# Dividing the probabilities by their row sums ahead of the turn, and adding two heads' outputs in one PSUM bank

## The chip, the cores and the metric

The kernel runs on one core of a Trainium2 chip. The metric is the device time of one execution in microseconds; the median of three runs stands for a kernel.

## What is computed

A transformer block: causal attention, a mixture-of-experts network, a second attention with low-rank queries and keys (latent attention), and the same expert network again, each behind a layer norm and added to x (4 batches of 512 tokens, width 512, float32). The change lies in the second attention, 16 heads of width 128:

```python
q = (hidden_states @ Wqa @ Wqb)            # per head: 64 plain columns, 64 rotated
c_kv, k_pe = split(hidden_states @ Wkva)   # 128 latent columns, 64 rotated
k_nope, v = split(c_kv @ Wkvb)             # per head
scores = einsum('bhqd,bhkd->bhqk', q_full, k_full) * scale
probs = softmax(where(causal, scores, min), axis=-1)
attn = einsum('bhqk,bhkd->bhqd', probs, v)
x = x + transpose(attn) @ Wo
```

## The kernel before

Every float32 operand of TensorE is split into a high part (rounded) and a low part (the rest); `product` (L72 to L76) makes three matmuls, high x high, high x low, low x high. ScalarE writes the high parts (a Copy into a rounded tile), VectorE or GpSimd the low ones (a subtraction).

The second attention works through eight pairs of heads (`over_pairs`: pair 0 and pair 7 unrolled, the six between in a loop of the engines). A pair has eight steps, batch b = 0 to 3 and in each the even and the odd head; step s = 8p + 2b + odd. Each engine has its own queue in the order of the code and is held by semaphores alone. In step s, three (head, batch) units are in flight: unit s is projected, unit u = s-1 goes through scores, softmax and probabilities times values, and unit v = s-2 gets its output projection. The order on TensorE (`mla_tensor`, step): `scores(u)` (12 matmuls in four query tiles of 128, with 256, 256, 384 and 512 keys, waiting for q_lo and k_lo), `project_q(s)` (9 matmuls), output tiles 0 and 1 of v (6), `turn(u)` (10 transposes of the probabilities `s`, L840, which waits until all four tiles are ready), `project_keys` in even steps (3, tiles called arena and w), `combine` in batch 0 (3: values' weight times output weight, into bank 3), output tiles 2 and 3 of v (6), `times_v(u)` (12, waiting for pt_lo). TensorE's outputs of tile t go to bank 6 + t % 2 and wait until the tile two before is added to x.

ScalarE (`mla_scalar`): four Exps with row sums (L968), `qf` (L986, the plain half of q), splits of the next weights (L951), pt_hi in three parts (L974), k_hi (L998), q_hi (L1002), after a combine wo_hi (L1009), o_hi (L1018) after times_v, and in even steps v_hi (L1021). VectorE (`mla_vector`): waits for all four score tiles, reciprocal of the row sums of v (L1071), four masks with row maxima (L1042), the rotation of q (L1231 to L1233), two adds to x (L1050, out = bank * inv + x, which divides by the row sum), pt_lo (L1056), k_lo, two more adds, wo_lo, o_lo (all L1060). GpSimd (`mla_gpsimd`): the rotation's sum into qf (L1120), which q_hi waits for; q_lo (L1130); v_lo (L1138); low parts of the weights (L958). SyncE loads the weights of the next pair.

In the last pair VectorE also does the layer norm statistics of batches 0 and 1 for the expert network (`mid`), and their norm tiles are woven into the last steps; the expert network starts behind the last outputs.

## Time and profile before

| | us |
|---|---|
| median of 3 runs | 2442.58 |
| lowest and highest | 2440.74, 2443.0 |
| the profiled execution (span) | 2440.7 |
| its own time, with what lies around the span | 2440.74 |
| second attention, first to last Exp | 1462.3 to 2148.5 |

In the timeline rows the first number is the start in us from the span's start, the second the duration; x10 is a run of ten instructions merged in one row; in brackets stands the engine's idle time before the instruction and what released it. PE is TensorE's matmuls, PEld its weight loads, DVE VectorE, ACT ScalarE, POOL GpSimd. Matmuls overlap, so the distance of two starts says more than a duration. A tile's name is that of its buffer: hq is used for q, v and o here, and xT for the keys.

### The profile page before, as it was taken

To read this page: it belongs to the slowest core of one execution; us is meant where nothing else is said; L and a number is where in the kernel's file an instruction comes from. 1 tells how busy PE (TensorE), PEld (TensorE's weight loads), DVE (VectorE), ACT (ScalarE), POOL (GpSimd) and SP (SyncE) were. 2 spreads that over 40 slices of the span, in tenths; PEclk is the share of its full clock that TensorE was granted. 3 is DMA by queue.
4 is the path that set the end of the run, shared out by engine and by line. 5 is a ranking of instruction groups with operands and counts; after the bars stand their busy time and mean duration, and the time that the engine had idled before them with its cause. 6 is when DMAs were issued, how large, how long until landed. Compare 5 with 4: busy or idle time off the path is not lost. (4 is left out here: it accounts for less than half of the span.)

```text
span 2440.7 us, 40753 instructions
## 1 busy us (share of the span) xinstructions
PE 2306.0 (94%) x12966; PEld 1979.7 (81%) x12966; DVE 1661.4 (68%) x3852; ACT 1120.8 (46%) x2649; POOL 611.0 (25%) x497
## 2 busy tenths in 40 slices
PE   6999999999999999978999779999999999889997
PEld 5889898989898988856788558888888888767886
DVE  7555555564655554577666748998998999975666
ACT  3444444343434443443333435665666566542334
POOL 1111111110111111135121323333333333234223
PEclk9999999999999999989999889999999999999998
DMA  4524333334242424224885200000000000017866
GB/s 167 180 93 141 132 109 136 132 104 168 92 179 92 154 104 143 105 86 184 295 284 189 77 19 1 19 19 0 18 18 18 0 18 18 18 53 272 278 237 233
DMA packets 101006, 279.83 MB, mean 115 GB/s; under 512 B 8840, under 2 KB 11272, under 8 KB 95264
## 3 DMA queue, kind: packets, MB, share of 16 engines
q1 hardware_dynamic: 80032, 222.81, 25.9%
q0 software_dynamic: 11360, 37.76, 4.0%
q10 hardware_dynamic: 9504, 17.85, 2.2%
q8 instruction: 62, 1.02, 0.2%
q14 instruction: 48, 0.39, 0.1%
HBM read 133.40 MB, written 144.98 MB: 114 GB/s over the span
## 5 line engine op out<-in xcount | busy, mean ns | idle before, releaser
L74 PE MATMUL bank<-xT_hi,w_hi 128*128 128x512 f32 x864 | 349.7, 405 | 18.6 <-POOL w_lo L700 5.7
L76 PE MATMUL bank<-xT_hi,w_lo 128*128 128x512 f32 x864 | 343.3, 397 | 0.0
L75 PE MATMUL bank<-xT_lo,w_hi 128*128 128x512 f32 x864 | 343.3, 397 | 0.0
L619 DVE TENSOR_TENSOR hq_lo<-bank,hq_hi 128x512 fp32r<-128x512 f32 (+1 forms) x256 | 157.1, 624 | 251.5 <-ACT hq_hi L555 104.7
L609 DVE SCALAR_TENSOR_TENSOR x<-bank,inv,x 128x512 f32<-128x512 f32 x256 | 182.0, 748 | 170.6 <-PE bank L76 170.6
L74 PE MATMUL bank<-wo_hi,hq_hi 128*128 128x512 f32 x576 | 232.3, 403 | 15.3 <-DVE x L1050 13.7
L75 PE MATMUL bank<-wo_lo,hq_hi 128*128 128x512 f32 x576 | 226.7, 393 | 0.0
L76 PE MATMUL bank<-wo_hi,hq_lo 128*128 128x512 f32 x576 | 226.5, 393 | 0.0
L74 PEld LDWEIGHTS bank<-xT_hi,w_hi 128*128 128x128 f32 x864 | 166.2, 192 | 54.8 <-DVE xT_lo L178 9.8
L76 PEld LDWEIGHTS bank<-xT_hi,w_lo 128*128 128x128 f32 x864 | 165.5, 192 | 35.6
L75 PEld LDWEIGHTS bank<-xT_lo,w_hi 128*128 128x128 f32 x864 | 165.8, 192 | 33.9
L1199 POOL TENSOR_TENSOR arena<-raw,arena 128x1024 fp32r<-128x1024 f32 x24 | 57.9, 2413 | 527.5 <-ACT arena L1188 509.2
L968 ACT ACTIVATE s<-s,top 128x128 f32<-128x128 f32 (+3 forms) x256 | 140.9, 552 | 95.7 <-DVE top L1042 95.5
L1050 DVE SCALAR_TENSOR_TENSOR x<-bank,inv,x 128x512 f32<-128x512 f32 x256 | 179.9, 743 | 3.4 <-PE bank L76 0.4
L497 ACT ACTIVATE s<-s,top 128x128 f32<-128x128 f32 (+3 forms) x256 | 141.1, 553 | 75.0 <-DVE top L601 75.0
L1120 POOL TENSOR_TENSOR qf<-ra,rb 64x512 f32<-64x512 f32 x64 | 82.4, 1288 | 337.4 <-DVE rb L1233 334.5
L563 ACT ACTIVATE hq_hi<-bank 128x512 fp32r<-128x512 f32 x64 | 38.2, 597 | 256.7 <-PE bank L76 256.7
L74 PEld LDWEIGHTS bank<-wo_hi,hq_hi 128*128 128x128 f32 x576 | 108.6, 188 | 54.4 <-DVE x L1050 27.3
L76 PEld LDWEIGHTS bank<-wo_hi,hq_lo 128*128 128x128 f32 x576 | 108.5, 188 | 23.9
L76 PE MATMUL bank<-pt_hi,hq_lo 128*128 128x256 f32 (+2 forms) x384 | 124.7, 325 | 0.0
L75 PE MATMUL bank<-pt_lo,hq_hi 128*128 128x256 f32 (+2 forms) x384 | 124.4, 324 | 0.0
L74 PE MATMUL bank<-pt_hi,hq_hi 128*128 128x256 f32 (+2 forms) x384 | 124.3, 324 | 0.0
(297 smaller groups left out, 6309.4 us busy)
## 6 DMA issues: line engine op xcount, KB each, us to landing
sorted_x<-blank SPq DMA_DIRECT2D x48, 1584.0 KB, 10.9
arena<-split_w SPq DMA_DIRECT2D x32, 1024.0 KB, 5.9
split_w<-arena SPq DMA_DIRECT2D x48, 512.0 KB, 3.0
raw<-dram_wr SPq DMA_DIRECT2D x24, 512.0 KB, 5.9
w_raw<-dram_wa SPq DMA_DIRECT2D x16, 512.0 KB, 3.8
arrived<-routed_y SPq DMA_DIRECT2D x8, 1024.0 KB, 8.2
w_raw<-dram_wb SPq DMA_DIRECT2D x8, 768.0 KB, 4.4
row_pt_hi<-sorted_x ACTq DMA_DIRECT2D x22, 264.0 KB, 4.2
```

The source lines that it names most:

```text
L74: nc.tensor.matmul(out, hi, mov_hi, start=first, stop=False)
L75: nc.tensor.matmul(out, hi, mov_lo, start=False, stop=False)
L76: return nc.tensor.matmul(out, lo, mov_hi, start=False, stop=last)
L497: nc.scalar.activation(at, at, ACT.Exp, bias=m.top[:, b, t:t + 1], scale=-1.0, accum_out=m.rowsum[:, b, t:t + 1]).then_inc(a.probs_ready, 1)
L563: nc.scalar.activation(m.o[HI][:, :], m.bank[5][:, :], ACT.Copy).then_inc(a.o_hi, 1)
L609: nc.vector.scalar_tensor_tensor(out=xt, in0=m.bank[6 + t % 2][:, :], scalar=m.inv[:, b, t:t + 1], in1=xt, op0=ALU.mult, op1=ALU.add).then ...
L619: return nc.vector.tensor_tensor(out, bank, hi.bitcast(F32), ALU.subtract).then_inc(done, 1)
L968: nc.scalar.activation(at, at, ACT.Exp, bias=m.top[:, odd, t:t + 1], scale=-1.0, accum_out=m.rowsum[:, odd, t:t + 1]).then_inc(a.probs_rea ...
L1050: nc.vector.scalar_tensor_tensor(out=xt, in0=m.bank[6 + t % 2][:, :], scalar=m.inv[:, odd, t:t + 1], in1=xt, op0=ALU.mult, op1=ALU.add).th ...
L1120: nc.gpsimd.tensor_tensor(m.qf[HALF:P, :], m.ra[HALF:P, :], m.rb[HALF:P, :], ALU.add).then_inc(a.rope_added, 1)
L1199: nc.gpsimd.tensor_tensor(m.raw_lo, m.raw, m.prep_hi_t.bitcast(F32), ALU.subtract).then_inc(m.prep_lo, 2)
```

## The change

The output of a head is no longer scaled when it is added. VectorE makes the reciprocals of the row sums right after the masks, in two halves (`invert`), and ScalarE multiplies the four tiles of `s` by them in place (a Copy with a scale from a tile) after the four Exps; `turn` waits for these. VectorE starts the first two masks after two score tiles instead of four; the two waits are carried by a one-column memset (`tick`).

As nothing differs any more between the heads of a pair in a batch, the outputs are made once for both: `output(w, ...)` adds both heads' products for a tile in one bank (6 matmuls), for w = 4p + b. Each step has two such tiles: an odd step tiles 0 and 1 of the batch before, an even step tiles 2 and 3 of the batch before that; and VectorE adds each with a plain `tensor_tensor`. The o tiles of four batches are kept in `m.os` (m.o, m.k, vw2, b2). `project_keys` now stands ahead of `turn`; only one output tile stands ahead of it instead of two. The combines move from batch 0 to batch 1, into banks 6 and 7; in the odd step of batch 1 the combine stands ahead of the turn and both output tiles behind it. ScalarE's `joined` (wo_hi) and VectorE's `join` (wo_lo) go with them, and weight part 3 too. After the last step four tiles of both heads are left (24 matmuls instead of 12).

```diff
@@ -819,6 +819,11 @@
+def pair_out(w):
+
+    return 2 * (w % 2)
+
+
 def mla_tensor(nc, pe, m, a, input_ready, after=nothing):
@@ -854,24 +859,25 @@
-    def output(v, odd, tiles):
-        if tiles[0] == 0:
-            pe.wait_ge(a.o_lo, v + 1)
-        for t in tiles:
-            ge(pe, a.y_added, NT * v + t - 1)
-            at = slice(t * P, t * P + P)
-            product(nc, m.bank[6 + t % 2][:, :], m.o[HI][:, at], m.o[LO][:, at],
-                    m.wo[HI][:, odd, :], m.wo[LO][:, odd, :], True, True).then_inc(a.y_done, 1)
+    def output(w, bw, t, p):
+
+        if t == 0:
+            pe.wait_ge(a.o_lo, 2 * w + 2)
+            if bw == 0:
+                pe.wait_ge(a.wo_lo, 2 * p + 2)
+        ge(pe, a.y_added, NT * w + t - 1)
+        at = slice(t * P, t * P + P)
+        for odd in range(2):
+            hi, lo = m.os[pair_out(bw) + odd]
+            last = product(nc, m.bank[6 + t % 2][:, :], hi[:, at], lo[:, at],
+                           m.wo[HI][:, odd, :], m.wo[LO][:, odd, :], odd == 0, odd == 1)
+        last.then_inc(a.y_done, 1)
     def project_q(s, p, b, odd):
         if b == 0:
             pe.wait_ge(a.w_lo, 4 * p + (3 if odd else 1))
         ge(pe, a.nope_out, s)
         ge(pe, a.rope_out, s)
-        if b == 0 and odd:
-            pe.wait_ge(a.wo_lo, 2 * p + 1)
-        if b == 1 and not odd:
-            pe.wait_ge(a.wo_lo, 2 * p + 2)
         for k in range(KQ):
@@ -884,50 +890,55 @@
-    def combine(s, p, odd):
+    def combine(p, odd):
         pe.wait_ge(a.w_lo, 4 * p + (4 if odd else 2))
-        pe.wait_ge(a.nope_out, s + 1)
-        pe.wait_ge(a.rope_out, s + 1)
-        product(nc, m.bank[3][:, :], m.w[HI][:, 896:1024], m.w[LO][:, 896:1024],
+        ge(pe, a.y_added, 4 * NT * p - 1 + odd)
+        product(nc, m.bank[6 + odd][:, :], m.w[HI][:, 896:1024], m.w[LO][:, 896:1024],
                 m.w[HI][:, 1024:1536], m.w[LO][:, 1024:1536], True, True).then_inc(a.combined, 1)
     def step(p, b, odd, n1, n2, new=True):
         s = 8 * p + 2 * b + odd
-        u, v = s - 1, s - 2
+        u = s - 1
         bu = b if odd else (b - 1) % B
+        w, bw, first = (4 * p + b - 1, (b - 1) % B, 0) if odd else (4 * p + b - 2, (b - 2) % B, 2)
+        joins = new and b == 1
         if first_pair(p) and not odd:
             input_ready(b)
         if n1:
             scores(u, bu)
         if new:
             project_q(s, p, b, odd)
-        if n2:
-            if b == 1:
-                pe.wait_ge(a.wo_lo, 2 * p + odd + 1)
-            output(v, odd, (0, 1))
+        if joins and odd:
+            combine(p, 1)
+        if n2 and not (joins and odd):
+            output(w, bw, first, p)
+        if new and not odd:
+            project_keys(s, b)
         if n1:
             turn(u)
-        if new and not odd:
-            project_keys(s, b)
-        if new and b == 0:
-            combine(s, p, odd)
+        if n2 and joins and odd:
+            output(w, bw, first, p)
         if n2:
-            output(v, odd, (2, 3))
+            output(w, bw, first + 1, p)
+        if joins and not odd:
+            combine(p, 0)
         if n1:
             times_v(u, 4 * p + b + odd)
     def steps(p):
         for b in range(B):
             for odd in range(2):
-                step(p, b, odd, b + odd > 0 or not first_pair(p), b > 0 or not first_pair(p))
+                begun = not first_pair(p)
+                step(p, b, odd, b + odd > 0 or begun, b >= (1 if odd else 2) or begun)
     over_pairs(pe, steps)
     after(0)
     step(PAIRS, 0, 0, True, True, new=False)
     after(1)
-    step(PAIRS, 0, 1, False, True, new=False)
+    for t in range(NT):
+        output(B * PAIRS - 1, B - 1, t, PAIRS - 1)
@@ -966,12 +977,26 @@
             nc.scalar.activation(at, at, ACT.Exp, bias=m.top[:, odd, t:t + 1], scale=-1.0,
-                                 accum_out=m.rowsum[:, odd, t:t + 1]).then_inc(a.probs_ready, 1)
+                                 accum_out=m.rowsum[:, odd, t:t + 1]).then_inc(a.exp_done, 1)
+        for t in range(NT):
+            if t % 2 == 0:
+                act.wait_ge(a.inverted, 2 * u + t // 2 + 1)
+            at = m.s[:, S_AT[t]:S_AT[t] + (t + 1) * P]
+            nc.scalar.activation(at, at, ACT.Copy, scale=m.inv[:, odd, t:t + 1]).then_inc(a.probs_ready, 1)
     def probs_hi(u):
         for g, (dst, n, src) in enumerate(((0, 512, 0), (512, 384, 1), (1024, 384, 2))):
             act.wait_ge(a.pt_done, 3 * u + g + 1)
             nc.scalar.activation(m.pt_hi[:, dst:dst + n], m.bank[src][:, 0:n], ACT.Copy).then_inc(a.pt_hi, 1)
+
+    def joined(p, odd):
+        act.wait_ge(a.combined, 2 * p + odd + 1)
+        if first_pair(p):
+            free(1)
+        else:
+            act.wait_ge(a.y_done, 4 * NT * p)
+        nc.scalar.activation(m.wo[HI][:, one(odd), :], m.bank[6 + odd][:, :].rearrange("p (a n) -> p a n", a=1),
+                             ACT.Copy).then_inc(a.wo_hi, 1)
@@ -988,6 +1013,8 @@
                 split_pair(nc, act, m, a, p, 2)
+            if b == 1 and odd:
+                joined(p, 1)
         if n1:
@@ -1000,22 +1027,16 @@
             nc.scalar.activation(m.q[HI][:, :], m.qf[:, :], ACT.Copy).then_inc(a.q_hi, 1)
-            if b == 0:
-                act.wait_ge(a.combined, 2 * p + odd + 1)
-                if first_pair(p):
-                    free(1)
-                else:
-                    act.wait_ge(a.y_done, 32 * p + 4 * odd - 4)
-                nc.scalar.activation(m.wo[HI][:, one(odd), :], m.bank[3][:, :].rearrange("p (a n) -> p a n", a=1),
-                                     ACT.Copy).then_inc(a.wo_hi, 1)
-                if not odd:
-                    split_pair(nc, act, m, a, p, 3)
+            if b == 1 and not odd:
+                joined(p, 0)
+                split_pair(nc, act, m, a, p, 3)
             if ahead:
                 split_pair(nc, act, m, a, p + 1, 1)
         if n1:
             act.wait_ge(a.av_done, u + 1)
-            ge(act, a.y_done, 4 * u)
-            nc.scalar.activation(m.o[HI][:, :], m.bank[5][:, :], ACT.Copy).then_inc(a.o_hi, 1)
+            w, slot = (4 * p + b, 0) if odd else (4 * p + b - 1, 1)
+            ge(act, a.y_done, NT * (w - 1))
+            nc.scalar.activation(m.os[pair_out(b if odd else (b - 1) % B) + slot][HI], m.bank[5][:, :], ACT.Copy).then_inc(a.o_hi, 1)
         if new and not odd:
@@ -1037,18 +1058,25 @@
         for t in range(NT):
+            if t % 2 == 0:
+                dve.wait_ge(a.scores_done, NT * u + t + 2)
+                nc.vector.memset(m.tick[:, t // 2:t // 2 + 1], 0.0)
             out, _ = scores_of(m, t)
             n = (t + 1) * P
             nc.vector.tensor_tensor_reduce(
                 out=m.s[:, S_AT[t]:S_AT[t] + n], in0=out[:, 0:n], in1=m.mask[:, S - n:S], scale=-SCALE,
                 scalar=FLT_MAX, op0=ALU.add, op1=ALU.min, accum_out=m.top[:, odd, t:t + 1]).then_inc(a.masked, 1)
-    def add_output(v, b, odd, tiles):
-        for t in tiles:
-            dve.wait_ge(a.y_done, NT * v + t + 1)
-            xt = m.x[:, b * NT + t, :]
-            nc.vector.scalar_tensor_tensor(out=xt, in0=m.bank[6 + t % 2][:, :], scalar=m.inv[:, odd, t:t + 1],
-                                           in1=xt, op0=ALU.mult, op1=ALU.add).then_inc(a.y_added, 1)
+    def invert(u, odd):
+        for half in range(2):
+            dve.wait_ge(a.exp_done, NT * u + 2 * half + 2)
+            at = (slice(None), odd, slice(2 * half, 2 * half + 2))
+            nc.vector.reciprocal(m.inv[at], m.rowsum[at]).then_inc(a.inverted, 1)
+
+    def add_output(w, bw, t):
+        dve.wait_ge(a.y_done, NT * w + t + 1)
+        xt = m.x[:, bw * NT + t, :]
+        nc.vector.tensor_tensor(xt, m.bank[6 + t % 2][:, :], xt, ALU.add).then_inc(a.y_added, 1)
@@ -1059,51 +1087,59 @@
+    def join(p, odd):
+        dve.wait_ge(a.wo_hi, 2 * p + odd + 1)
+        flat = m.bank[6 + odd][:, :].rearrange("p (a n) -> p a n", a=1)
+        rest(m.wo[LO][:, one(odd), :], flat, m.wo[HI][:, one(odd), :], a.wo_lo)
+
     def step(p, b, odd, n1, n2, new=True, mid=None):
         s = 8 * p + 2 * b + odd
-        u, v, bv = s - 1, s - 2, (b - 1) % B
+        u = s - 1
+        w, bw, first = (4 * p + b - 1, (b - 1) % B, 0) if odd else (4 * p + b - 2, (b - 2) % B, 2)
         if mid:
-            dve.wait_ge(a.y_added, NT * (s - 2))
             mid()
         if n1:
-            dve.wait_ge(a.scores_done, NT * (u + 1))
-        if n2:
-            nc.vector.reciprocal(m.inv[:, odd, :], m.rowsum[:, odd, :]).then_inc(a.inverted, 1)
-        if n1:
             mask_and_max(u, 1 - odd)
+            invert(u, 1 - odd)
         if new:
             dve.wait_ge(a.proj_done, s + 1)
             ge(dve, a.rope_added, s)
             rotate(nc, m, m.bank[3]).then_inc(a.rope_out, 1)
+        if new and b == 1 and odd:
+            join(p, 1)
         if n2:
-            dve.wait_ge(a.inverted, v + 1)
-            add_output(v, bv, odd, (0, 1))
+            add_output(w, bw, first)
         if n1:
             probs_lo(u)
         if new:
             dve.wait_ge(a.k_hi, s + 1)
             rest(m.xT[LO][0:HALF, b, KQ, :], m.bank[4][HALF * odd:HALF * odd + HALF, :], m.xT[HI][0:HALF, b, KQ, :], a.k_lo)
         if n2:
-            add_output(v, bv, odd, (2, 3))
-        if new and b == 0:
-            dve.wait_ge(a.wo_hi, 2 * p + odd + 1)
-            flat = m.bank[3][:, :].rearrange("p (a n) -> p a n", a=1)
-            rest(m.wo[LO][:, one(odd), :], flat, m.wo[HI][:, one(odd), :], a.wo_lo)
+            add_output(w, bw, first + 1)
+        if new and b == 1 and not odd:
+            join(p, 0)
         if n1:
             dve.wait_ge(a.o_hi, u + 1)
-            rest(m.o[LO][:, :], m.bank[5][:, :], m.o[HI][:, :], a.o_lo)
+            hi, lo = m.os[pair_out(b if odd else (b - 1) % B) + (0 if odd else 1)]
+            rest(lo, m.bank[5][:, :], hi, a.o_lo)
+
+    def measured(p, odd):
+        dve.wait_ge(a.y_added, NT * (4 * p + odd + 1))
+        mid(odd)
     def steps(p):
         for b in range(B):
             for odd in range(2):
-                step(p, b, odd, b + odd > 0 or not first_pair(p), b > 0 or not first_pair(p),
-                     mid=(lambda: mid(odd)) if last_pair(p) and b == B - 1 else None)
+                begun = not first_pair(p)
+                step(p, b, odd, b + odd > 0 or begun, b >= (1 if odd else 2) or begun,
+                     mid=(lambda: measured(p, odd)) if last_pair(p) and b == B - 1 else None)
     over_pairs(dve, steps)
     after(0)
     step(PAIRS, 0, 0, True, True, new=False, mid=late)
     after(1)
-    step(PAIRS, 0, 1, False, True, new=False)
+    for t in range(NT):
+        add_output(B * PAIRS - 1, B - 1, t)
@@ -1115,8 +1151,8 @@
                 ge(pool, a.v_lo, 4 * p + b + odd)
-                if b == 0:
-                    pool.wait_ge(a.w_lo, 4 * p + (4 if odd else 2))
+                if (b, odd) in ((0, 0), (1, 1)):
+                    pool.wait_ge(a.w_lo, 4 * p + 2 + 2 * odd)
                 nc.gpsimd.tensor_tensor(m.qf[HALF:P, :], m.ra[HALF:P, :], m.rb[HALF:P, :],
@@ -1129,14 +1165,14 @@
                                         ALU.subtract).then_inc(a.q_lo, 1)
-                if b == 0 and not odd:
-                    rest_pair(nc, pool, m, a, p, 3)
                 if ahead:
                     rest_pair(nc, pool, m, a, p + 1, 1)
                 if not odd:
                     pool.wait_ge(a.v_hi, 4 * p + b + 1)
                     nc.gpsimd.tensor_tensor(m.v[LO][:, :], m.ctok[:, b, :], m.v[HI][:, :].bitcast(F32),
                                             ALU.subtract).then_inc(a.v_lo, 1)
+                if b == 1 and not odd:
+                    rest_pair(nc, pool, m, a, p, 3)
...
@@ -1791,10 +1827,12 @@
     logits(1)
+    if L:
+        act.wait_ge(a.y_done, a.outputs - NT)
     hidden(0, 1)
     norm_root_scalar(nc, act, m, n, r, 3)
     norm_tile(2, 0)
-    act.wait_ge(a.y_done, NT * B * H)
+    act.wait_ge(a.y_done, a.outputs)
     hidden(1, 0)
...
@@ -2355,10 +2395,12 @@
         m.b1 = sb("b1", [P, SHARED, KH])
-        m.bias = sb("bias", [P, KH])
-        m.b2 = sb("b2", [P, 2, D])
+        m.tick = sb("tick", [P, 2])
+        m.b2 = plain("b2", [P, 2, D])
         m.vw_raw = m.ctok[:, 2:4, :]
         m.vw2 = pair("vw2", [P, ROW])
+        spare_out = [full(f"pair_out_{n}", "b2", slice(i * D, (i + 1) * D), F32R)[:, :] for i, n in enumerate(("hi", "lo"))]
+        m.os = [m.o, m.k, [t[:, 0:D] for t in m.vw2], spare_out]
         m.lt = [m.w_raw[0:2 * E, 1024:1536], m.xn[0:2 * E, 0, :]]
...
```

## Rows read from the trace of the kernel before

**Rows 1.** The page, busy time of each engine, share of the span and instructions

```profile
PE 2306.0 (94%) x12966; PEld 1979.7 (81%) x12966; DVE 1661.4 (68%) x3852; ACT 1120.8 (46%) x2649; POOL 611.0 (25%) x497
```

**Rows 2.** One window of the loop: length, busy time by engine, granted clock, DMA

```profile
1600.00:1700.00 100.00, 98.42 (x541) 84.36 (x539) 90.36 (x204) 62.45 (x157) 35.13 (x28) 1.00 0.03 11
```

**Rows 3.** Waits from 1500 to 2100 us: who waited for whom, us, times, longest

```profile
PEld bank L74 <- DVE x L1050: 23.0, 49, 0.8
```

**Rows 4.** Timeline of TensorE, an even and an odd step: start us, us, instruction

```profile
1770.13 0.39 PE L74 MATMUL bank<-xT_hi,w_hi 128*128 128x512 f32 x1
...
1773.56 1.25 PE L840 MATMUL bank<-ident,s 128*128 128x128 f32 x10
1774.57 0.48 PE L74 MATMUL bank<-arena,w_hi 128*128 128x512 f32 x1
...
1775.34 0.49 PE L74 MATMUL bank<-wo_hi,hq_hi 128*128 128x512 f32 x1
...
1778.76 0.28 PE L74 MATMUL bank<-xT_hi,hq_hi 128*128 128x256 f32 x1
...
1780.70 0.39 PE L74 MATMUL bank<-xT_hi,w_hi 128*128 128x512 f32 x1
...
1784.13 1.25 PE L840 MATMUL bank<-ident,s 128*128 128x128 f32 x10
1785.91 0.50 PE L74 MATMUL bank<-wo_hi,hq_hi 128*128 128x512 f32 x1 [0.53 <-DVE x L1050]
```

**Rows 5.** Timeline of VectorE: four of the reciprocals that head the steps

```profile
1706.28 0.18 DVE L1071 RECIPROCAL inv<-rowsum 128x4 f32<-128x4 f32 x1 [0.61 <-PE bank L76]
...
1717.43 0.18 DVE L1071 RECIPROCAL inv<-rowsum 128x4 f32<-128x4 f32 x1 [0.62 <-PE bank L76]
...
1728.02 0.18 DVE L1071 RECIPROCAL inv<-rowsum 128x4 f32<-128x4 f32 x1
...
1791.48 0.18 DVE L1071 RECIPROCAL inv<-rowsum 128x4 f32<-128x4 f32 x1 [0.62 <-PE bank L76]
```

**Rows 6.** Timeline of VectorE in the odd step: reciprocal and start of the rotation

```profile
1780.90 0.18 DVE L1071 RECIPROCAL inv<-rowsum 128x4 f32<-128x4 f32 x1 [0.62 <-PE bank L76]
...
1782.97 0.69 DVE L1231 TENSOR_TENSOR ra<-bank,raw 64x512 f32<-64x512 f32 x1 [0.27 <-PE bank L76]
```

**Rows 7.** Timeline of ScalarE: q_hi in the even step, last Exp in the odd

```profile
1776.04 0.62 ACT L1002 ACTIVATE hq_hi<-qf 128x512 fp32r<-128x512 f32 x1
...
1782.80 0.71 ACT L968 ACTIVATE s<-s,top 128x512 f32<-128x512 f32 x1
...
1783.50 0.57 ACT L986 ACTIVATE qf<-bank 64x512 f32<-64x512 f32 x1
```

**Rows 8.** Groups by line: busy us, mean ns of one, idle before, releaser

```profile
L968 ACT ACTIVATE s<-s,top 128x128 f32<-128x128 f32 (+3 forms) x256 | 140.9, 552 | 95.7 <-DVE top L1042 95.5
...
L1050 DVE SCALAR_TENSOR_TENSOR x<-bank,inv,x 128x512 f32<-128x512 f32 x256 | 179.9, 743 | 3.4 <-PE bank L76 0.4
...
L1002 ACT ACTIVATE hq_hi<-qf 128x512 fp32r<-128x512 f32 x64 | 39.7, 621 | 2.9 <-POOL qf L1120 2.9
...
L2011 ACT ACTIVATE arrived<-arrived,g 128x512 f32<-128x512 f32 x16 | 10.0, 708 | 0.0
```

**Rows 9.** Timeline of GpSimd and TensorE, second step of the first pair

```profile
1468.62 1.28 POOL L1130 TENSOR_TENSOR hq_lo<-qf,hq_hi 128x512 fp32r<-128x512 f32 x1 [0.80 <-ACT hq_hi L1002]
...
1470.15 0.36 PE L74 MATMUL bank<-xT_hi,hq_hi 128*128 128x256 f32 x1 [0.65 <-POOL hq_lo L1130]
```

**Rows 10.** Timeline of TensorE, the end of the loop

```profile
2133.24 1.31 PE L840 MATMUL bank<-ident,s 128*128 128x128 f32 x10 [2.87 <-ACT s L968]
...
2135.27 0.80 PE L74 MATMUL bank<-wo_hi,hq_hi 128*128 128x512 f32 x1 [0.71 <-DVE x L1050]
...
2149.40 1.31 PE L840 MATMUL bank<-ident,s 128*128 128x128 f32 x10 [1.59 <-ACT s L968]
...
2160.57 0.50 PE L74 MATMUL bank<-wo_hi,hq_hi 128*128 128x512 f32 x1 [0.90 <-DVE x L1050]
```

More of the change, by code:

```diff
@@ L1654, in ffn_tensor @@
     up(0, 0, 0)
-    pe.wait_ge(a.y_added, NT * B * H)
+    pe.wait_ge(a.y_added, a.outputs)
     turn_logits(0)
@@ L2121, in ffn_sync @@
     load_split(sp, ws, 2 * E, whole, [t[:, 0:1024] for t in m.w], f.w1_in)
-    sp.wait_ge(a.y_done, NT * B * H)
+    sp.wait_ge(a.y_done, a.outputs)
     load_split(sp, ws, 2 * E + 1, whole, m.wo1, f.w2_in)
@@ L2203, in __init__ @@
         self.projections = 1 if mla else 2
+        self.outputs = NT * B * (PAIRS if mla else H)
         self.parts = 2
@@ L2210, in __init__ @@
             self.rope_added = sem("rope_added")
+            self.exp_done = sem("exp_done")
         else:
```

## The prediction

> **What bounds the kernel now.** I read the busy shares and the slices of the page first, then the second attention by windows, then its waits, then one step of the loop engine by engine. TensorE is 94% busy over the span [rows 1]; inside the loop it is at 98%, VectorE at 90%, ScalarE at 62%, and the granted clock is the full 2.4 GHz level [rows 2]. So TensorE sets the pace, and what can be won are its gaps. Between 1500 and 2100 us they have one name: the weight load of L74 waits for VectorE's add to x, L1050, 23.0 us in 49 waits [rows 3].
>
> The loop has eight steps for a pair of heads (batch b = 0 to 3, even and odd head). T0 is the time at which TensorE has issued the last score matmul and goes on to project_q. In the even step that begins at 1770.13 the turn of the probabilities starts at T0+3.43, the keys at +4.44, the second half of the outputs at +5.21, the next scores at +8.63, and the next T0 comes at +10.57 (1780.70). In the odd step the turn starts at +3.43 too; there are no keys, but the outputs start only at +5.21, after a wait of 0.53 for L1050, so that scores and T0 come as late as in the even step [rows 4]. So an odd step with 0.7 us less work takes as long as an even one: VectorE's adds pace it. Over a pair the reciprocals at the head of the steps lie at 1706.28, 1717.43, 1728.02 and 1791.48: 11.15, 10.59 and six steps of 10.58 us, 85.2 in all [rows 5]. With the gaps taken out: even 1.94 (scores) + 2.07 (project_q) + 1.36 + 1.01 (turn) + 0.77 (keys) + 1.37 + 1.93 (times_v) = 10.45, odd 9.7, two combines of 0.70: 82.0 to 82.2. Some 3.0 us a pair, 24 us in eight, is all that a relief of VectorE alone could give.
>
> **What goes.** A step has four adds of 0.743 us [rows 8], in all 2.97; after, it has two plain adds, which I price at the 0.69 of a two-input VectorE operation on a PSUM tile (the rotation's, [rows 6]). That frees 1.5 us a step; two waits by memset and a second reciprocal take 0.2 to 0.3 back. Output tiles are now two steps apart on a bank, so the wait on L1050 goes. TensorE's matmul count stays: 4 tiles x 2 heads x 3 products are the same 24, in one accumulation.
>
> **What comes, and where it lies.** Two things are put ahead of the turn: the divides, and in even steps the keys (0.77).
>
> The chain to the turn, before: the last scores are seen at T0+0.20 (reciprocal, 1780.90), the four masks are through at +2.00 (0.27 before 1782.97), last Exp from +2.10 to its read-out at +2.90 [rows 6, 7]; the turn at +3.43 had 0.5 us to spare. After: the first two masks run before T0 (VectorE is free by then, its last operation of a step ends some 0.4 us before). The tick, priced 0.08 (a memset of one column is in no row; the bounds are 0 and the 0.18 of the small reciprocal), ends at +0.28; masks 2 and 3, somewhat over 1.1 of the 1.7 that four took from +0.30, end at +1.46; the last Exp starts at +1.50, and the next ScalarE operation can follow 0.70 later, +2.20 (1782.80 to 1783.50). So splitting the wait gains 0.6 us. Then four divides. A Copy with a scale read from a tile, 128x512 float32 in SBUF, took 0.708 us (L2011) against 0.621 for a plain Copy (L1002), and just as long as the Exp of that size, 0.708 [rows 8]. I therefore price all four by the Exps of L968: mean 0.552, together 2.21 (about 0.41, 0.50, 0.60, 0.71), less 0.1 at each of three joints (Exp and read-out, 0.71 and 0.19, took 0.70 up to the start of the next operation, 0.1 a joint [rows 7]): 1.93 us; by the plain Copy it would be 1.55. The reciprocals fit inside it (exp read out at +2.30, reciprocal 0.18, needed by the third divide at about +2.9). Ready at +4.13, turn at **+4.18**. TensorE has work up to +3.43 in odd steps and +4.2 in even ones: odd steps stall 0.75, even ones hardly.
>
> Who waits for the later turn: pt_hi on ScalarE, behind it k_hi and q_hi, then q_lo on GpSimd, then the next scores. From the turn to the end of q_hi are 3.10 us (1773.56 to 1776.66 [rows 4, 7]), then 0.07 and 1.30 of q_lo. Where a score matmul waited for q_lo it came 0.25 after it (1469.90 to 1470.15, [rows 9]) and its phase was 0.07 longer. I take 0.15: scores 4.62 after the turn, T0+8.80, next T0 at **+10.80**. TensorE's own work after the turn is 4.31 in either step, so it waits 0.2 to 0.3 there. The old slack (5.20 from turn to scores) is what hid this chain; in odd steps the adds' wait gave it, in even ones the keys, which now stand ahead of the turn. qf, also behind the divides, ends before pt_hi starts. The rotation starts 0.15 later behind the second reciprocal: it costs nothing, except in the odd step of batch 3, where part 0 of the weights sits on GpSimd between the rotation's sum and q_lo: there q_hi too is pushed 0.15 by the split on ScalarE, 10.95.
>
> The combines move from batch 0 to batch 1. Even, batch 0: 11.15 becomes 10.80. Even, batch 1: 4.2 + 1.01 + 1.37 + 0.70 + 1.93 + 1.94 = 11.2. **Odd, batch 1** is the dear one. Its cover ahead of the turn is project_q and a combine, 2.77, so the turn at 4.18 means 1.4 idle; it ends at 5.25. The first output now needs wo_lo: ScalarE makes wo_hi behind divides and qf (4.51 to 5.10), VectorE subtracts to 5.8. Outputs 5.9 to 8.7. VectorE's add waits for the first output (7.5), and probs_lo is queued behind it: first part at 8.85, times_v 8.9 to 10.9, T0 at 12.9. That is 2.3 over the 10.57 of before.
>
> A pair: 5 x 10.80 + 10.95 + 11.2 + 12.9 = 89.05, **3.85 more** than 85.2. The first pair has no outputs yet in two steps; I count 7.75 pairs: +30.
>
> **The end.** In the last three turns VectorE comes late from norm work, so the split wait gains nothing and the divides stand bare: the last two, at 2133.24 and 2149.40, had TensorE idle 2.87 and 1.59 before them [rows 10], and the one ahead of them is like the first of these; each comes 1.9 later. In the first two about half is given back, since afterwards TensorE waited for adds that are now fewer. The last outputs are 24 matmuls, 5.5 us, instead of 12 in 4.0 (12 x 0.228 and restarts, 3.1, with a gap of 0.90 [rows 10]). Together +1 +1 +1.9 +1.5 = +5.4. The expert network begins behind it and I pass this on whole. The moves on SP's and GpSimd's queues (part 3 of the weights behind v_lo) push the second combine by 0.2 us, inside a stall.
>
> Sum: 2440.7 (span, and 2440.74 the profiled execution's time, the lowest of three) + 30 + 5.4 = 2476. The median of the runs is 1.8 higher; I leave the number at 2476.
>
> **Rivals.**
> 1. TensorE paces it (faster). If turn to q_lo were hidden and the divides fitted in the 0.5 us of old slack plus the 0.6 gained, all of the 3.0 a pair comes: -24 + 5 = 2422. It decides by one point: divides under 1.2 us in odd steps and q_lo within 4.3 of the turn. The row of L2011 alone, 0.708 for one of four, and 4.47 from turn to q_lo speak against it. With the divides free but the q chain as it is, a pair comes near 86, about no change (2445).
> 2. Divides at the plain Copy's price: each odd step 0.38 shorter, 4 x 8 x 0.38 = 12, and the end 1: 2463.
> 3. The stalls of batch 1, odd, don't stack (wo_hi early, only the turn's 0.7 stays): 1.6 x 8 = 13 less, 2463.
> 4. The clock falls in that step. Rows: after a gap of 1.59 ten transposes still took 1.31, and after 0.90 a matmul took 0.50; after 2.87, and 0.71 more, an output matmul took 0.80, and six like it cost some 1.4 us more than at the higher clock: the level of 1.2 GHz [rows 10]. The gap of 1.4 plus 0.65 lies between. In every pair: 8 x 1.4 = +11, 2487.
> By the Trainium skill, "TensorE: Matmul & The Clock Gate", section "HAM oscillation — how this bites in real kernels", waits inside a loop can throttle the clock again in every pass. The trace agrees where the gap was 2.87 us, and not where it was 1.59; by the rule the time would be rival 4's.
> 5. The adds aren't the pace now, so freeing VectorE changes nothing: the wait on L1050 and the equal length of odd and even steps speak against it, and it would only leave the costs (2490 and more).
>
> **Chances.** Forecast 0.50; rival 1 with its half case 0.14; 2 and 3 0.12 each; 4 0.08; 5 0.04. Low end 2450, below rivals 2 and 3 and what both give together; high end 2492, with GpSimd's 0.25 in place of 0.15 in every step (+6) and the clock. What measurement can tell from no change is 0.2%, 4.9 us. Faster 0.09, same 0.07, slower 0.84.
>
> **What would show it.** Right: reciprocal pairs per step, no wait on the add; in odd steps the turn at T0+4.2 with TensorE waiting for the divide; scores waiting for q_lo; T0 to T0 10.8; batch 1 odd near 12.9, with VectorE's add waiting ahead of pt_lo; ScalarE's busy share up to about 75% of the loop. Wrong: divides of 0.62 or less, steps of 10.3, scores that start as soon as times_v is issued, or wo_lo ready before the turn ends.

## The result and the profile after

| | before | after |
|---|---|---|
| median, us | 2442.59 | 2494.95 |
| lowest and highest | 2440.74, 2443.0 | 2492.32, 2496.54 |
| span of the profiled execution | 2440.7 | 2494.7 |
| ratio, 95% interval | | 1.0214 [1.0201, 1.0226] |

The change costs 52.4 us. The forecast was 2476 with a range up to 2492: the direction is right, the size is not. The page, the window that answers to [rows 2], the waits that answer to [rows 3] (who waited for whom, us, times, longest), and the groups that answer to [rows 8]:

```profile
PE 2333.9 (94%) x12966; PEld 1990.9 (80%) x12966; DVE 1587.2 (64%) x3916; ACT 1235.3 (50%) x2905; POOL 610.3 (24%) x497
```

```profile
1600.00:1700.00 100.00, 94.76 (x509) 79.80 (x508) 75.17 (x198) 72.92 (x179) 33.73 (x26) 1.00 0.04 12
```

```profile
DVE inv L1074 <- ACT s L979: 53.8, 57, 2.2
...
PEld bank L845 <- ACT s L985: 44.1, 53, 2.8
```

```profile
L979 ACT ACTIVATE s<-s,top 128x128 f32<-128x128 f32 (+3 forms) x256 | 142.6, 558 | 67.9 <-DVE top L1066 57.1 <-issue 8.1
L985 ACT ACTIVATE s<-s,inv 128x128 f32<-128x128 f32 (+3 forms) x256 | 122.0, 547 | 0.0
...
L1079 DVE TENSOR_TENSOR x<-bank,x 128x512 f32<-128x512 f32 x128 | 88.1, 688 | 24.2 <-PE bank L76 21.6
```

VectorE is relieved (90% to 75% in the window) and TensorE's wait for its adds is gone. In its place TensorE waits for the divides, L985, 44.1 us where it waited 23.0 before, and its share in the window falls from 98 to 95% (this window holds one of the long steps told of below). The longest of these waits, 2.8 us, is far above the 0.46 of an ordinary odd step: the mean hides two kinds.

**An ordinary step.** Timeline of TensorE, an odd step from T0 = 1778.21 and an even one from 1788.96, to lay beside [rows 4]:

```profile
1778.21 0.39 PE L74 MATMUL bank<-xT_hi,w_hi 128*128 128x512 f32 x1
...
1782.31 1.31 PE L845 MATMUL bank<-ident,s 128*128 128x128 f32 x10 [0.46 <-ACT s L985]
...
1786.92 0.39 PE L74 MATMUL bank<-xT_hi,hq_hi 128*128 128x256 f32 x1
...
1788.96 0.39 PE L74 MATMUL bank<-xT_hi,w_hi 128*128 128x512 f32 x1
...
1793.13 1.25 PE L845 MATMUL bank<-ident,s 128*128 128x128 f32 x10
...
1797.56 0.35 PE L74 MATMUL bank<-xT_hi,hq_hi 128*128 128x256 f32 x1
...
1799.57 0.39 PE L74 MATMUL bank<-xT_hi,w_hi 128*128 128x512 f32 x1
```

The turn starts at T0+4.10 and +4.17, the scores at +8.71 and +8.60, and the next T0 comes after 10.75 and 10.61 us.

**The odd step of batch 1**, TensorE and then VectorE:

```profile
1754.73 0.39 PE L74 MATMUL bank<-xT_hi,w_hi 128*128 128x512 f32 x1
...
1758.83 1.31 PE L845 MATMUL bank<-ident,s 128*128 128x128 f32 x10 [0.79 <-ACT s L985]
1760.59 0.49 PE L74 MATMUL bank<-wo_hi,hq_hi 128*128 128x512 f32 x1 [0.45 <-DVE wo_lo L1088]
...
1763.62 0.50 PE L74 MATMUL bank<-pt_hi,hq_hi 128*128 128x512 f32 x1
...
1767.62 0.39 PE L74 MATMUL bank<-xT_hi,w_hi 128*128 128x512 f32 x1
```

```profile
1762.28 0.69 DVE L1079 TENSOR_TENSOR x<-bank,x 128x512 f32<-128x512 f32 x1 [1.82 <-PE bank L76]
1762.88 1.61 DVE L1084 TENSOR_TENSOR pt_lo<-bank,pt_hi 128x512 fp32r<-128x512 f32 x3
```

The three stalls stack as foretold: turn at +4.10, outputs at +5.86 behind wo_lo, times_v at +8.89 behind an add that itself had waited 1.82; the step takes 12.89.

**What nobody had in the sum.** The distances from step to step (VectorE's second tick to the next) inside one pass of the loop are, from batch 0 even to batch 3 odd, 10.62, 10.76, 11.22, 12.88, 10.60, 10.75, 10.61, 10.88: 88.3 in all. But the first of these is 10.62 only in the first pass of the loop and in the last pair, which stands behind it. Behind each of the five jumps back it is 13.12, 14.40, 14.68, 14.61 and 14.67: 18.4 us more in all. Here is one of them, on ScalarE:

```profile
1718.94 0.40 ACT L979 ACTIVATE s<-s,top 128x128 f32<-128x128 f32 x1 [1.99 <-DVE top L1066]
...
1721.00 0.51 ACT L979 ACTIVATE s<-s,top 128x256 f32<-128x256 f32 x1 [1.57 <-issue]
...
1722.82 1.90 ACT L985 ACTIVATE s<-s,inv 128x128 f32<-128x128 f32 x4
```

VectorE and TensorE at the same place:

```profile
1717.81 0.08 DVE L1066 DVE_READ_ACCUMULATOR2_ANT top<- 128x1 f32 x1
```

```profile
1724.77 1.78 PE L845 MATMUL bank<-ident,s 128*128 128x128 f32 x10 [2.11 <-ACT s L985]
...
1726.20 0.77 PE L74 MATMUL bank<-wo_hi,hq_hi 128*128 128x512 f32 x1
1726.77 0.63 PE L75 MATMUL bank<-wo_lo,hq_hi 128*128 128x512 f32 x1
```

The first Exp comes 1.05 us after its mask's read-out ended at 1717.89, where 0.04 is usual, and the second one 1.57 later than it could, for no reason that the profile can name: "issue". TensorE loses 2.11 us in front of the turn, and then runs ten transposes in 1.78 instead of 1.31 and the next matmuls in 0.63 to 0.77 instead of 0.39, at the lower of its two levels, 1.2 GHz, up to about 1728.5.

Behind the first of the five jumps TensorE waited as long, and the clock stayed at 2.4 GHz:

```profile
1634.17 1.31 PE L845 MATMUL bank<-ident,s 128*128 128x128 f32 x10 [2.31 <-ACT s L985]
1635.24 0.47 PE L74 MATMUL bank<-wo_hi,hq_hi 128*128 128x512 f32 x1
```

So the 18.4 us have two parts (0.5 is left over). The waits ahead of the turn are 2.31, 2.11, 2.40, 2.30 and 2.34 us, 11.5 in all. From the turn to the first matmul of times_v it is 2.54 us behind the first jump and 4.13 to 4.15 behind the other four, at a mean granted clock of 0.59: 6.4 us for the clock. That is why the first of the long steps is the shortest, 13.12.

Waits of ScalarE from 1500 to 2150 us, after; and then the queue of instruction packets (packets, MB) on the page of before and on that of after:

```profile
ACT s L979 <- issue: 8.1, 5, 1.8
```

```profile
q14 instruction: 48, 0.39, 0.1%
```

```profile
q14 instruction: 73, 0.60, 0.1%
```

Between 1700 and 2000 us that queue has 19 packets in the changed kernel (below) and none in the kernel before.

**The end.** Timeline of TensorE, the last three turns, for [rows 10]:

```profile
2163.22 2.39 PE L845 MATMUL bank<-ident,s 128*128 128x128 f32 x10 [4.57 <-ACT s L985]
2180.62 2.39 PE L845 MATMUL bank<-ident,s 128*128 128x128 f32 x10 [4.62 <-ACT s L985]
...
2198.80 1.38 PE L845 MATMUL bank<-ident,s 128*128 128x128 f32 x10 [3.35 <-ACT s L985]
```

Before, the last two of them waited 2.87 and 1.59 [rows 10], the first one 3.79. The same timeline behind the last turn: of the kernel after, the first output of the last turn, the first of the 24 last output matmuls, and the expert network's first matmul; then the first of the three turns, the 12 last outputs and the expert network in the kernel before:

```profile
2199.87 0.74 PE L74 MATMUL bank<-wo_hi,hq_hi 128*128 128x512 f32 x1
...
2209.02 0.47 PE L74 MATMUL bank<-wo_hi,vw_hi 128*128 128x512 f32 x1
...
2214.67 0.39 PE L1590 MATMUL bank<-xT_hi,gw 128*16 128x512 f32 x1
```

```profile
2118.27 2.39 PE L840 MATMUL bank<-ident,s 128*128 128x128 f32 x10 [3.79 <-ACT s L968]
...
2158.04 0.47 PE L74 MATMUL bank<-wo_hi,hq_hi 128*128 128x512 f32 x1
...
2162.06 0.40 PE L1554 MATMUL bank<-xT_hi,gw 128*16 128x512 f32 x1
```

From turn to turn it is 14.97 and 16.16 us before, 17.40 and 18.18 after; from the last turn to the last outputs 8.64 and 10.22; from these to the expert network 4.02 and 5.65.

### The profile page after: what moved, and what is told of

It is laid out like the page before. It is cut to its first block and busy times, and to the rows that moved or that the text cites. A ratio compares the mean times of both kernels' runs of the same rounds, so it can differ in the third digit from the quotient of the medians.

```text
span 2494.7 us, 41011 instructions
## 1 busy us (share of the span) xinstructions
PE 2333.9 (94%) x12966; PEld 1990.9 (80%) x12966; DVE 1587.2 (64%) x3916; ACT 1235.3 (50%) x2905; POOL 610.3 (24%) x497
## 5 line engine op out<-in xcount | busy, mean ns | idle before, releaser
L609 DVE SCALAR_TENSOR_TENSOR x<-bank,inv,x 128x512 f32<-128x512 f32 x256 | 182.1, 748 | 170.4 <-PE bank L76 170.4
L74 PE MATMUL bank<-wo_hi,hq_hi 128*128 128x512 f32 x448 | 182.8, 408 | 4.3 <-DVE wo_lo L1088 3.2
L75 PE MATMUL bank<-wo_lo,hq_hi 128*128 128x512 f32 x448 | 178.9, 399 | 0.0
L76 PE MATMUL bank<-wo_hi,hq_lo 128*128 128x512 f32 x448 | 177.9, 397 | 0.0
L845 PE MATMUL bank<-ident,s 128*128 128x128 f32 x640 | 88.0, 287 | 44.0 <-ACT s L985 44.0
L845 PEld LDWEIGHTS bank<-ident,s 128*128 128x128 f32 x640 | 72.9, 146 | 66.6 <-ACT s L985 66.6
L1066 DVE CUSTOM_DVE_ANT_0 s<-bank,mask 128x128 f32<-128x128 f32 (+3 forms) x256 | 114.6, 486 | 16.3 <-issue 14.0
## 6 DMA issues: line engine op xcount, KB each, us to landing
sorted_x<-blank SPq DMA_DIRECT2D x48, 1584.0 KB, 10.6
```

Source lines behind the costliest of these rows:

```text
L74: nc.tensor.matmul(out, hi, mov_hi, start=first, stop=False)
L75: nc.tensor.matmul(out, hi, mov_lo, start=False, stop=False)
L76: return nc.tensor.matmul(out, lo, mov_hi, start=False, stop=last)
L609: nc.vector.scalar_tensor_tensor(out=xt, in0=m.bank[6 + t % 2][:, :], scalar=m.inv[:, b, t:t + 1], in1=xt, op0=ALU.mult, op1=ALU.add).then ...
L845: last = nc.tensor.transpose(m.bank[min(j, 2)][:, col:col + P], m.s[:, S_AT[t] + j * P:S_AT[t] + j * P + P], m.ident[:, :])
L1066: nc.vector.tensor_tensor_reduce(out=m.s[:, S_AT[t]:S_AT[t] + n], in0=out[:, 0:n], in1=m.mask[:, S - n:S], scale=-SCALE, scalar=FLT_MAX, o ...
```

## The experiments

Theory A says that some 18 us of the 52 are ScalarE fetching its loop's code anew at each jump back, and that the rest is the divides' delay and the end. Its rivals: the whole is the divides and what queues behind them; or the long steps come from the weights' DMA that falls into the same step. Edits are against the kernel before or after, as said. Each ratio is to the kernel before, run on the same chip.

**1. After, ScalarE's pairs written out.** The same instructions, no jump.

```diff
+def over_unrolled(steps):
+    for p in range(PAIRS):
+        steps(p)
...
-    over_pairs(act, steps)
+    over_unrolled(steps)
```

> The changed kernel with ScalarE's pairs written out (eight pairs one after another instead of a loop over six); nothing else. In the trace after, the step behind each of five jumps back of ScalarE's loop lasts 13.1 to 14.7 us instead of 10.6, with 1.6 us of 'issue' ahead of its second Exp. Theory A (ScalarE's loop body, grown by 32 divides and their waits, no longer fits where instructions are kept, and is fetched again behind each jump): these stalls go, 18 us less, 2477, no 'issue' ahead of L979 in the loop, first steps of a pair 10.6 to 10.8. Rival B (the stall is a data wait on VectorE that the profile names wrongly): nothing changes, 2495.

Measured: 2474.9 us, 1.0136 [1.0119, 1.0153], 20 less than the changed kernel. Every even step of batch 0 in the loop takes 10.62 to 10.65, no "issue" wait on ScalarE is left, and TensorE's wait for the divides falls from 44.1 to 32.6 us.

**2. Before, ScalarE's pairs written out** in the same way: was the loop dear there too?

> The kernel before with ScalarE's pairs written out. Theory A: its body still fits, so nothing is to be had: 2442.6 within 0.2%. If a jump itself cost something in the kernel before too, up to 5 x 1.7 = 8 us less, 2434.

Measured: 2442.47 us, 0.9999 [0.9989, 1.0009]. The kernel before paid nothing for its loop.

**3. Experiment 1 with divides of one column.** Only the first column of each probability tile is divided, so the output is another.

```diff
-            at = m.s[:, S_AT[t]:S_AT[t] + (t + 1) * P]
+            at = m.s[:, S_AT[t]:S_AT[t] + 1]
             nc.scalar.activation(at, at, ACT.Copy, scale=m.inv[:, odd, t:t + 1]).then_inc(a.probs_ready, 1)
```

> e1 with each divide on one column instead of 128 to 512 (so the probabilities aren't divided beyond the first column; the output differs). It takes 1.93 us of chain down to some 0.5. Theory (the divides stand ahead of the turn): the turn comes at T0+3.4 in odd steps (TensorE's own pace) instead of 4.2, odd steps go from 10.7 to 10.05, even ones stay at 10.6 because the keys are ahead of the turn, the odd step of batch 1 goes from 12.9 to 12.3, the end is 4 us shorter: e1 less some 20 to 23, 2455. Rival (the length is set by the joined outputs, not by the divides): e1 less under 5.

Measured: 2454.43 us, 1.0051 [1.0034, 1.0067]. The columns of the divides are worth 20.5 us (four divides of one column still take 0.84). The steps of a pair now sum up to 86.4 (10.62, 10.12, 11.22, 12.42, 10.56, 10.12, 10.60, 10.75), and the turns at the end wait 3.59, 3.56 and 1.47:

```profile
2124.23 2.39 PE L851 MATMUL bank<-ident,s 128*128 128x128 f32 x10 [3.59 <-ACT s L992]
2140.63 2.39 PE L851 MATMUL bank<-ident,s 128*128 128x128 f32 x10 [3.56 <-ACT s L992]
2157.45 1.31 PE L851 MATMUL bank<-ident,s 128*128 128x128 f32 x10 [1.47 <-ACT s L992]
```

So even with such short divides the change loses 12 us: 1.2 in each pair and the rest at the end. In the pair the odd step of batch 1 alone is 1.85 us longer than before, and the other seven together are 0.6 shorter.

**4 and 5. Before, with one-column Copies at the end of each step on ScalarE**, 4 and then 8 a step, 32 and 64 in the loop's body. If the mere length of the body brings the fetch, it should appear.

```diff
+        if new:
+            pad(2 * b + odd)
+
+    def pad(at):
+        for i in range(8):
+            nc.scalar.activation(m.pad[:, 8 * at + i:8 * at + i + 1], m.ident[:, 0:1], ACT.Copy)
```

> The kernel before with four more one-column Copies on ScalarE at the end of each step of the second attention, where it waits 1.2 to 2.3 us anyway: as many added instructions in the loop as the divides are, with no part in the chain. Theory A: 'issue' ahead of the second Exp behind each of the five jumps, 2 to 4 us each, 2450 to 2460. Rival B: no such wait, 2443 (at most 2446 where the four Copies of 0.2 us delay an Exp).

> The kernel before with eight (not four) more one-column Copies a step on ScalarE, 64 in its loop body; the change adds 32 divides and the waits that go with them. Theory A (the body must fit): instruction fetches in the loop rise from the 8 or 9 of the kernel before and of the run with four, towards the 32 of the kernel after, 'issue' appears behind the five jumps, 8 to 18 us longer, 2450 to 2460. If it stays at 2442.5 with 9 fetches, size isn't what counts and A falls.

Measured: 2442.57 us, 1.0002 [0.9992, 1.0012], and 2442.74 us, 1.0000 [0.999, 1.0009]. No stall, no packet between 1700 and 2000 us, although the second body is longer than that of the changed kernel. Theory A in the form that any body as long as the changed kernel's is fetched anew has fallen. The fetch in the changed kernel is still there, so the length alone can't be its cause.

**6. Experiment 1 with the keys behind the turn again.**

```diff
-        if new and not odd:
-            project_keys(s, b)
         if n1:
             turn(u)
+        if new and not odd:
+            project_keys(s, b)
```

> The changed kernel with ScalarE written out (2474.9) and project_keys back behind the turn. The prediction says that the keys fill the time that the divides leave open, at no cost: with them behind, even steps have the turn at T0+4.2 with 0.7 idle ahead of it, and then 5.1 us of TensorE's own work to the scores: 11.2 to 11.3 instead of 10.6 to 10.8, four in a pair: 20 us longer, 2494. Rival (the keys ahead of the turn are what pushes q_lo and the next scores back): shorter, 2470.

Measured: 2493.2 us, 1.0211 [1.0194, 1.0228]. Even steps go from 10.6 to 11.22: the 0.77 us of keys do fill the gap ahead of the turn.

**7. Before, with the changed kernel's split mask wait alone**, both ticks among it.

```diff
         for t in range(NT):
+            if t % 2 == 0:
+                dve.wait_ge(a.scores_done, NT * u + t + 2)
+                nc.vector.memset(m.tick[:, t // 2:t // 2 + 1], 0.0)
...
-        if n1:
-            dve.wait_ge(a.scores_done, NT * (u + 1))
```

> The kernel before with the split wait of the masks alone (two masks after two score tiles, a one-column memset carries each wait). There ScalarE and the turn had 0.5 us to spare and the adds set the pace, so nothing: 2442 within 0.2%. Rival: VectorE's chain is what counts and an earlier start of the masks brings up to 0.3 us a step, 2425.

Measured: 2441.99 us, 1.0001 [0.9991, 1.0011]. Where VectorE's adds set the pace, an earlier mask gives nothing.

**8. Experiment 1 with the masks waiting for all four tiles.**

```diff
-            if t % 2 == 0:
-                dve.wait_ge(a.scores_done, NT * u + t + 2)
-                nc.vector.memset(m.tick[:, t // 2:t // 2 + 1], 0.0)
+            if t == 0:
+                dve.wait_ge(a.scores_done, NT * (u + 1))
+                nc.vector.memset(m.tick[:, 0:1], 0.0)
```

> The changed kernel with ScalarE written out and the masks waiting for all four score tiles again, as before the change. The prediction gives the split 0.6 us of the chain to the turn, all of it on the path: each step 0.55 to 0.65 longer, 60 steps: +36, 2511. Rival (another chain, that of q_lo, hides it): under +10.

Measured: 2513.99 us, 1.029 [1.0273, 1.0307], 39 more than experiment 1: 0.6 us a step in 64 steps. The same edit that was worth nothing in experiment 7 is worth all of its 0.6 us once the chain mask, Exp, divide, turn sets the pace.

**9 to 12. Where the body lies.** Counted in the built programs, with the read-outs of the accumulators, ScalarE's loop body has 230 instructions before, 278 after, 262 in experiment 4 and 294 in experiment 5; and it starts 25 instructions earlier before, 7 later in experiment 4 and 39 later in experiment 5 than in the changed kernel. The packets hold 8.2 KB each (0.60 MB in 73). If code is kept in whole blocks, the number of blocks that a body touches depends on where it begins. So I left the changed kernel's loop alone and put one-column Copies only into the first pair, which stands ahead of it:

```diff
+        if new and first_pair(p):
+            for i in range(8):
+                nc.scalar.activation(m.pad[:, i:i + 1], m.ident[:, 0:1], ACT.Copy)
```

Eight a step begin the body 64 instructions later, with 3 it is 24, with 16 it is 128. The other run is experiment 5 with 16 Copies in every step.

> The changed kernel, ScalarE's loop kept, with 8 one-column Copies at the end of each step of the first pair alone (64 in all, ahead of the loop, none in its body). The body is as long as before but starts 64 instructions later. Known so far: the two e2/e4/e5 kernels show that neither writing out the loop nor 64 more instructions in the body of the kernel before bring or take anything, and their instruction fetch fell silent after the first pass, while in the changed kernel it goes on in every pass. Theory P (place: whether the body stays resident depends on how it lies over the blocks in which it is fetched): the 'issue' waits of 1.6 us and the 14.7 us steps go, 2475 us. Theory S (something in the body itself, its waits with register values or its pointer operands, makes it too large): nothing changes but 1 us or less for the Copies, 2495 us, and the fetch goes on at 4 to 6 packets a pass.

> The kernel before with 16 one-column Copies a step on ScalarE, 128 in the loop's body, which then holds 326 instructions by the program against 246 in the changed kernel. Theory S in its form by count (a body over some size is fetched anew in each pass): the fetch does not fall silent, 2 or more packets a pass, and if the fetch is not hidden by ScalarE's idle time at the jump, 5 stalls of 1 to 3 us, 2448 to 2458 us. Theory P: no rule by count, either result is possible, though with a body so long a silent fetch would rule a count out. In both: 16 Copies take 1.6 us a step at a place where ScalarE idled 1.6 to 1.7 us, so up to 0.5 us a step may be lost for that alone, at most 2470 us; the read of the first exps after each jump tells a stall from this.

> The changed kernel, ScalarE's loop kept, with 16 one-column Copies at the end of each step of the first pair alone: its loop's body starts 128 instructions later. With 64 Copies ahead of the loop the 18 us of stalls were gone and the fetch silent. Counted in the built programs (the read-outs of the accumulators with them) the body of the changed kernel is 278 instructions long. Theory B (the body stays resident if it touches three blocks of 128 instructions, 8 KB each as the packets of the fetch are, and is fetched anew in each pass if it touches four; with the body where the changed kernel has it, it touches four, and 64 or 24 instructions on it touches three): 128 on is the same place in a block, so the stalls are back, 4 to 6 packets a pass, 2495 to 2499 us with up to 4 us for the Copies in the first pair. Theory C (any later start will do, or the Copies help otherwise): 2475 to 2480 us, no packets between 1700 and 2000.

> The same with 3 Copies a step of the first pair, 24 in all. Theory B: a boundary of the blocks lies within the first 22 instructions of the changed kernel's body (from its length of 278 against 2 x 128 + 22, and it agrees with the bodies of the four padded kernels that did or didn't fetch); 24 instructions on, the body starts behind that boundary and touches three blocks: stalls gone, 2475 us. A theory that needs more distance (blocks of 256 and more, or a share of the 64): 2495 us.

| kernel | body starts (after = 0) | length | packets of q14, 1700 to 2000 | long steps | us, ratio |
|---|---|---|---|---|---|
| before | -25 | 230 | 0 | none | 2442.6 |
| after | 0 | 278 | 19 | 13.1 to 14.7 | 2494.95 |
| experiment 4 | 7 | 262 | 0 | none | 2442.57 |
| experiment 5 | 39 | 294 | 0 | none | 2442.74 |
| after, 24 later | 24 | 278 | 0 | none | 2477.64, 1.0144 [1.0126, 1.0162] |
| after, 64 later | 64 | 278 | 0 | none | 2475.49, 1.0138 [1.0121, 1.0155] |
| after, 128 later | 128 | 278 | 19 | 13.2 to 14.8 | 2495.76, 1.0218 [1.02, 1.0236] |
| before, 128 in the body | 103 | 358 | 18 | 11.94 to 12.06 for 11.15 | 2447.65, 1.0022 [1.0012, 1.0032] |

The window 1700 to 2000 by DMA queue, of the changed kernel, of the one 64 later (where no instruction packet is left) and of the one 128 later:

```profile
q1 hardware_dynamic: 864, 3.34, 3.2%
q14 instruction: 19, 0.16, 0.2%
```

```profile
q1 hardware_dynamic: 864, 3.34, 3.1%
```

```profile
q1 hardware_dynamic: 864, 3.34, 3.1%
q14 instruction: 19, 0.16, 0.1%
```

The queue of the weights, q1, moves the same 864 packets and 3.34 MB in all three, so the rival that blames the weights' DMA falls.

And the first Exps behind the same jump as above, 64 later, on ScalarE:

```profile
1712.10 0.40 ACT L979 ACTIVATE s<-s,top 128x128 f32<-128x128 f32 x1 [0.98 <-DVE top L1069]
1712.40 0.19 ACT L979 ACTIVATION_READ_ACCUMULATOR s<-s,top 128x1 f32 x1
1712.50 0.50 ACT L979 ACTIVATE s<-s,top 128x256 f32<-128x256 f32 x1
```

Adding 64 instructions that compute nothing makes the changed kernel 19.5 us faster, 24 do nearly as well, and 128 bring all of the loss back. At one and the same length the place decides, and it repeats: 128 later is the same place, 64 later is not. One reading fits all eight rows: blocks of 128 instructions, a boundary within the first 22 instructions of the changed kernel's body, and a body that stays while it touches three blocks and is fetched anew in each pass if it touches four. The rows "24 later" and "128 later" were foretold by it. The size of the block and the limit of three are inferred from packets and times, not seen. By this reading the length counts too: a body of 278 has room for most starting points, and one of 358 for few; no run tried the 358 at another place.

By the Trainium skill, "Advanced Engine Details and Errata", section "ISA Cache", the store of instructions is 32 KB on this engine, in lines of 16 KB or 256 instructions. Its 32 KB agree with the runs if one of four blocks of 8 KB is taken by what is read ahead of the jump, which no row shows. Its line does not. With two lines of 256 instructions, the changed kernel's body would have to touch three lines to be fetched anew; started 128 later it would touch two and be silent, but it has 19 packets and 2495.76 us, and a packet holds 8.2 KB. The section says that the size of the block can be set for each engine, so a setting other than the one it names is not ruled out by these runs.

The last row shows that the kernel before pays too with a body of 358 instructions at that place. Its stall bears another name: the first Exp behind the jump comes 1.3 us after its mask's read-out and the profile blames the mask; TensorE's turns wait for it five times, 1.1 us at most. ScalarE and VectorE in that kernel, and TensorE's wait from 1500 to 2100:

```profile
1706.84 0.40 ACT L968 ACTIVATE s<-s,top 128x128 f32<-128x128 f32 x1 [1.51 <-DVE top L1048]
```

```profile
1705.47 0.08 DVE L1048 DVE_READ_ACCUMULATOR2_ANT top<- 128x1 f32 x1
```

```profile
PEld bank L840 <- ACT s L968: 5.2, 5, 1.1
```

Of the 5.5 us of that kernel, 4.2 are these five steps (11.94 to 12.06 instead of 11.15). That it is less than 18.4 goes with the slack ahead of its turn, with no second late Exp, and with the clock, which was granted in full (1.00) from 1706 to 1716.

## Why the prediction was right and where it failed

**The account.** Of the 54.0 us by which the span grew, the steps give 24 (a pair 88.3 against 85.2, times 7.75), the five jumps 18.4, the end about 9.3; 52.6 is what the expert network starts late (2162.06 to 2214.67), and 1.4 come behind it (the 0.9 that is missing between the parts and 52.6 lies in the first pair and where the stretches were cut). The forecast had 30, 0 and 5.4.

**The step that failed.** "What comes, and where it lies" prices ScalarE's new instructions by their durations and by who waits for them. That 48 more in the body and 25 more ahead of it could make ScalarE fetch its code in every pass was no term of the sum and no rival. It is worth 18.4 us by the steps (11.5 of waits ahead of the turn, 6.4 of the lower clock behind them), and 19.5 by moving the body 64 instructions. Without it the same kernel takes 2475, one us from the forecast. That is partly luck: the pairs were forecast 6 too dear and the end 4 too cheap, and the sum started from the lowest run, 1.8 under the median.

**The chain to the turn: right.** Foretold T0+4.18, measured +4.10 (odd) and +4.17 (even). The divides take 1.90 us for four (foretold 1.93), 0.547 each on the mean: the pointer-scaled Copy costs what an Exp of the size costs, as L2011 had it, so rival 2 falls. The split wait gives its 0.6 (experiment 8), the keys fill the even step (experiment 6).

**From the turn to the scores: a little off.** I took 4.62 for both kinds. The odd step has 4.61 and a length of 10.75 instead of 10.80; the even ones last 10.60 to 10.62. I had let GpSimd's q_lo delay both alike, and the even steps wait less for it: their scores come 4.43 after the turn. Three even steps at 0.19 each and some 0.2 in the others: the pair is 0.75 shorter than the 89.05 of the forecast, 6 us over all pairs.

**Batch 1, odd: right** (12.9 foretold, 12.89), with each of the three stalls at its place, so rival 3 falls. Rival 4, the clock, falls for the place it was meant for: after gaps of 0.79 and 0.45 the matmuls went on at 0.39 to 0.40, the 2.4 GHz level. These gaps are shorter than the 1.4 and 0.65 that the rival weighed. But the level did drop behind gaps of 2.11 to 2.40 us at four of the five jumps, and 6.4 of the 18.4 are this.

By the Trainium skill, "TensorE: Matmul & The Clock Gate", section "HAM oscillation — how this bites in real kernels", waits inside a loop can throttle the clock again in every pass. The trace agrees behind four of the five jumps, and neither behind the first (a gap of 2.31 us) nor in batch 1, for which I had weighed it.

**The end: mis-sized, 5.4 for 9.3.** The forecast was +1, +1, +1.9 for the three turns and +1.5 for the double last outputs. Measured, by the differences of the starts above: 1.7 up to the first turn (from VectorE's first operation for the softmax of that step, 2115.53 and 2158.74), 2.4 to the second, 2.0 to the third, 1.6 from there to the last outputs, and 1.6 for these. The outputs and the third turn are as priced. The half that was to be given back in the first two turns was not (2.1 us). And the 1.6 behind the last turn is the clock: before it waited 1.59 and the next output matmul took 0.48, after it waited 3.35 and the same matmul took 0.74, with those that follow at 0.63, the level of 1.2 GHz. Likewise the second turn's transposes, 2.39 behind a wait of 4.62 and 1.31 behind one of 2.87; there the kernel before had its slow matmuls too, but only behind the transposes. I had weighed the clock for batch 1 and not here, where the gaps already were long.

**Rival 1** was half right in its half case: with the divides at one column a pair takes 86.4, where it said "near 86"; the time is 2454, where it said 2445, and only some 3 of these 9 us lie in the pairs. **Rival 5** falls: the wait on the adds is gone, as foretold; what was won by it, the new chain took.

## What to carry to other kernels

Before instructions are added to an engine's loop, look at the queue of instruction packets inside the loop: if it is silent, no code is fetched there, and the addition may end that. Where a loop's first step is longer than the same step elsewhere, with "issue" waits or a first instruction that comes an us after its releaser, write the loop out or move its start by a few idle instructions before anything else is blamed. And an operation put ahead of a wait that many steps share costs its whole length once the slack of that wait (here 0.5 us) is used up, whatever it relieves elsewhere.

## What the hardware showed that was not expected

- A loop body of 278 instructions on ScalarE was fetched anew in each pass (19 packets in 300 us) at one place and not at all 24 or 64 instructions further on; 128 further on it was again. Price in the pass shown: 1.0 us ahead of the first Exp and 1.6 ahead of the second. By the steps it is 2.5 us where TensorE's clock held and 3.8 to 4.1 where it fell.
- The same stall shows under two names: "issue" in the changed kernel, and a wait for the mask, which had ended 1.3 us earlier, in the kernel before with 128 Copies in its body.
- Gaps of TensorE of 0.79 and 0.45 us in one step left the clock at 2.4 GHz; behind the jumps one of 2.31 left it there too, and four of 2.11 to 2.40 were followed by matmuls at 1.2 GHz. The kernel started 128 later repeats it: the clock held behind 2.37 and fell behind 2.21, 2.33, 2.10 and 2.52. The length of the gap alone doesn't tell which.
- ScalarE's code written out over eight pairs costs nothing (2442.47 against 2442.6), although it is all fetched once.
- A pointer-scaled Copy in place on SBUF takes as long as the Exp of its size: 0.547 us against 0.558 on the mean of the four sizes.
